# A transformer block on eight cores: four 256-wide opening blocks, token tiles loaded ahead of later masks, and part of the mask sums on ScalarE

## The edit

The opening has four blocks of 256 columns in place of five. Its order of work does the first two blocks over all 16 tiles, the second two tiles behind the first, and then the third and the fourth. GpSimd issues all token tiles behind the second block's weights; only the first eight mask pieces lie in token slots, and from the ninth on they go through the two buffers of `reg`. ScalarE sums mask pieces 4 to 11. The first block has a layout of its own on the host, with the two columns of ones in it, so that its halves are loaded as plain slices. In the middle, VectorE does tiles 2 and 3 ahead of the wait for the weights that it did between tiles 1 and 2 before, the squares of x are spread anew, and the transposes of tile 0 come one step earlier.

```diff
--- before.py
+++ after.py
@@ -31,8 +31,7 @@
 G1 = list(range(8, 16))
 BANKS = 8
-WIDTHS = [256, 256, 128, 128, 256]
-NARROW = len(WIDTHS)
+NARROW = 4
 C0W = NW + 2
...
@@ -105,21 +104,20 @@
 PACE = {2: (7, 11), 3: (7, 15), 4: (6, 11), 5: (6, 15), 6: (5, 11), 7: (5, 15)}
-NCA = 11
+NCA = 10
 NCB = 8
-FIRST = """k0 0.0 n0 1.0 n1 0.1 2.0 n2 1.1 3.0 n3 2.1 4.0 3.1 n4 5.0 4.1 n5 6.0 5.1 n6
-7.0 6.1 n7 8.0 7.1 n8 9.0 8.1 n9 9.1 0.2 1.2 2.2 10.0 3.2 n10 4.2 11.0 10.1 n11
-5.2 6.2 7.2 11.1 8.2 9.2 10.2 12.0 11.2 n12 0.3 13.0 12.1 n13 12.2 1.3 13.1 13.2
-2.3 3.3 4.3 5.3 6.3 7.3 8.3 9.3 10.3 11.3 14.0 12.3 n14 13.3 15.0 14.1 n15 14.2
-14.3 15.1 15.2 15.3 0.4 1.4 2.4 3.4 4.4 5.4 6.4 7.4 8.4 9.4 10.4 11.4 12.4 13.4
-14.4 15.4""".split()
-
-
-
-BEHIND = ({2: [0], 3: [1], 4: [2], 5: [3, 4], 6: [5], 7: [6, 7]},
+FIRST = """k0 0.0 n0 1.0 n1 2.0 3.0 n2 0.1 4.0 n3 1.1 5.0 n4 2.1 6.0 n5 3.1 7.0 n6 4.1 8.0
+n7 5.1 9.0 n8 6.1 10.0 n9 7.1 11.0 n10 8.1 12.0 n11 9.1 13.0 n12 10.1 14.0 n13
+11.1 15.0 n14 12.1 n15 13.1 14.1 15.1 0.2 1.2 2.2 3.2 4.2 5.2 6.2 7.2 8.2 9.2
+10.2 11.2 12.2 13.2 14.2 15.2 0.3 1.3 2.3 3.3 4.3 5.3 6.3 7.3 8.3 9.3 10.3 11.3
+12.3 13.3 14.3 15.3""".split()
+
+
+
+BEHIND = ({1: [0], 2: [1], 3: [2], 4: [3], 5: [4], 6: [5], 7: [6, 7]},
           {3: [8], 4: [9], 5: [10], 6: [11, 12], 7: [13], 8: [14], 9: [15]})
@@ -133,13 +131,13 @@
         else:
             yield "a", JA[int(c)], [int(t)]
-    for job in JA[5:10]:
+    for job in JA[4:9]:
         for sub in job.subs:
             yield "a", job, sub
-    for sub in JA[10].subs[:2]:
-        yield "a", JA[10], sub
+    for sub in JA[9].subs[:2]:
+        yield "a", JA[9], sub
     n = 0
-    for job in JA[10:]:
+    for job in JA[9:]:
         for sub in job.subs[-2:]:
@@ -255,25 +253,26 @@
-SQUARES = {136: [0, 1], 137: [2, 3], 138: [4], 139: [5], 141: [6], 142: [7],
...
-SQUARES_TH = {1: [22, 23, 24, 25], 2: [28, 29]}
+SQUARES = {121: [0, 1], 122: [2, 3], 123: [4], 124: [5], 125: [6, 7], 126: [8],
...
+SQUARES_TH = {2: [30, 31]}
...
@@ -390,7 +387,7 @@
     def mpiece(q):
-        if q < 16:
+        if q < 8:
             return xT[:, 8 * D + q * 2048:8 * D + (q + 1) * 2048]
...
@@ -470,39 +468,44 @@
+    def wait_mask(eng, q):
+
+        if 4 <= q < 12:
+            eng.wait_ge(c_ma, 2 * (q - 3))
+        else:
+            eng.wait_ge(c_mr, q + 1 if q < 4 else q - 7)
+
     with nc.Block() as block:
                 for q in range(q0, q0 + n):
-                    if q in (16, 17):
+                    if q in (8, 9):
                         g.wait_ge(c_wm, 1)
-                    if q >= 18:
-                        g.wait_ge(c_mr, q - 1)
+                    if q >= 10:
+                        wait_mask(g, q - 2)
                     g.dma_start(mpiece(q), mk[q // 8][:, (q % 8) * 2048:
                                                       (q % 8 + 1) * 2048]
-                                ).then_inc(s_me[q] if q < 16 else s_m[q % 2], 16)
+                                ).then_inc(s_me[q] if q < 8 else s_m[q % 2], 16)
             def token_rows(t):
-                if t >= 8:
-                    g.wait_ge(c_mr, 2 * (t - 8) + 2)
+                if 8 <= t < 12:
+                    wait_mask(g, 2 * (t - 8) + 1)
                 g.dma_start(slot(t), xp_ap[t * 128:(t + 1) * 128, :]
-                w, z = JA[c].nw, 32 * JA[c].n0
-                g.dma_start(wslot(c, 32 * w), wtn[:, z:z + 32 * w]).then_inc(s_n[c], 16)
+                g.dma_start(wslot(c), wtn[c - 1]).then_inc(s_n[c], 16)
                 elif before is not None:
-                    for e in ((2, 3) if before == 3 else (before,)):
-                        what, n = CNT.item_free[e]
-                        g.wait_ge(free_sem[what], n)
+                    what, n = CNT.item_free[before]
+                    g.wait_ge(free_sem[what], n)
                 g.dma_start(dst, src).then_inc(s_w[where], 16)
...
@@ -528,11 +531,8 @@
                 b_piece(j, 1)
             def first_half(h):
-                first = wslot(0).rearrange("p (k n) -> p k n", k=KC, n=C0W)
-                g.dma_start(first[:, 16 * h:16 * h + 16, 0:NW],
-                            wtn[:, 16 * h * NW:(16 * h + 16) * NW].rearrange(
-                                "p (k n) -> p k n", k=16, n=NW)
-                            ).then_inc(s_n[0] if h else s_wa, 16)
+                z = slice(16 * h * C0W, 16 * (h + 1) * C0W)
+                g.dma_start(wslot(0)[:, z], wt0[:, z]).then_inc(s_n[0] if h else s_wa, 16)
@@ -541,27 +541,19 @@
             token_rows(1)
             columns(1)
-            for t in range(2, 10):
+            for t in range(2, NT):
                 token_rows(t)
-            mask_of(8, 2)
+            mask_of(8, 4)
             columns(2)
-            token_rows(10)
-            token_rows(11)
-            mask_of(10, 2)
+            mask_of(12, 4)
             columns(3)
-            token_rows(12)
-            token_rows(13)
-            mask_of(12, 4)
-            columns(4)
-            token_rows(14)
-            token_rows(15)
             mask_of(16, 8)
+            a_piece(JA[4], 0)
+            a_piece(JA[4], 1)
+            mask_of(24, 8)
             a_piece(JA[5], 0)
-            a_piece(JA[5], 1)
-            mask_of(24, 8)
-            a_piece(JA[6], 0)
             made = 32
-            for j in range(6, len(JA)):
+            for j in range(5, len(JA)):
                 if made < NPIECE:
@@ -792,10 +784,25 @@
             tp = 0
             ev = 0
+            def mask_sums(q):
+
+                if q < 8:
+                    sc.wait_ge(s_me[q], 16)
+                else:
+                    sc.wait_ge(s_m[q % 2], 16 * (q // 2 - 3))
+                for b in range(2):
+                    n = 2 * (q - 4) + b
+                    if n:
+                        sc.wait_ge(c_ma, n)
+                    sc.activation(junk[:], mpiece(q)[:, 1024 * b:1024 * (b + 1)],
+                                  AF.Copy, accum_out=msum[:, 2 * q + b:2 * q + b + 1]
+                                  ).then_inc(c_ma, 1)
+
             def squares(n):
                 if n == 0:
+                    sc.wait_ge(c_ma, 16)
                     sc.wait_ge(c_nm, 1)
@@ -819,6 +826,10 @@
             d = 0
+            mask_sums(4)
+            mask_sums(5)
+            after = {1: [6, 7], CNT.mm_of["a", 0, 15]: [8, 9],
+                     CNT.mm_of["a", 0, 15] + 1: [10], CNT.mm_of["a", 0, 15] + 2: [11]}
             for kind, job, tiles in steps():
@@ -887,6 +898,8 @@
                         sc.wait_ge(c_ev, ev)
                         d += 1
+                        for q in after.get(m, []):
+                            mask_sums(q)
                         for n in SQUARES.get(m, []):
@@ -919,15 +932,19 @@
                 for q in range(q0, q0 + n):
-                    if q < 16:
+                    if q < 8:
                         v.wait_ge(s_me[q], 16)
                     else:
-                        v.wait_ge(s_m[q % 2], 16 * (q // 2 - 7))
+                        v.wait_ge(s_m[q % 2], 16 * (q // 2 - 3))
                     v.tensor_reduce(msum[:, 2 * q:2 * q + 2],
                                     AX.X, ALU.add).then_inc(c_mr, 1)
-                v.wait_ge(c_mr, q0 + n)
+                mask_set(q0, n)
+
+            def mask_set(q0, n):
+
+                wait_mask(v, q0 + n - 1)
                 vf(v.tensor_scalar(bm[:, 2 * q0:2 * (q0 + n)],
@@ -1206,46 +1223,32 @@
             vf(v.memset(S("i1", 0, 8), NEG_BIG))
             v.memset(ones[:], 1.0).then_inc(c_on, 1)
-            vf(v.memset(first[:, :, NW:C0W], 1.0))
             mask_of(0, 4)
             centred(0)
-            mask_of(4, 1)
             centred(1)
-            mask_of(5, 3)
+            mask_set(4, 4)
             masked(JA[1], 0)
-            for t in range(2, 9):
+            for t in range(2, NT):
                 centred(t)
-            mask_of(8, 1)
-            centred(9)
-            mask_of(9, 1)
+            mask_set(8, 4)
             masked(JA[2], 0)
-            centred(10)
-            mask_of(10, 1)
-            centred(11)
-            mask_of(11, 1)
+            mask_of(12, 4)
             masked(JA[3], 0)
-            centred(12)
-            mask_of(12, 1)
-            centred(13)
-            mask_of(13, 3)
-            masked(JA[4], 0)
-            centred(14)
-            centred(15)
             v.wait_ge(c_xs, NT)
             mask_of(16, 8)
+            masked(JA[4], 0)
+            masked(JA[4], 1)
+            mask_of(24, 8)
             masked(JA[5], 0)
-            masked(JA[5], 1)
-            mask_of(24, 8)
-            masked(JA[6], 0)
             mask_of(32, 8)
             made = 40
-            for j in range(6, 11):
+            for j in range(5, 10):
                 masked(JA[j], 1)
@@ -1254,24 +1257,24 @@
             between(0)
             rows(0)
-            masked(JA[11], 1)
             between(2)
             rows(1)
-            masked(JA[12], 0)
             between(3)
```

(40 more changed lines are left out.)

## The program it belongs to

```python
def attn(data, weight, mask):              # 4096 x 4096, mask in blocks of 32 x 32
    block_mask = mask.reshape(nb, 32, kb, 32).sum(axis=(1, 3)) > 0
    w_masked = weight * repeat(block_mask)
    return einsum('bsk,nk->bsn', data, w_masked)

def ffn(xf, base_W, gate_W, lora_A, lora_B):   # 28 experts, rank 8, top 2
    base = xf @ base_W.T
    gate_full = scatter(softmax(top2(xf @ gate_W.T)))
    h = einsum('nd,erd->ner', xf, lora_A) * (gate_full * 2.0)[:, :, None]
    return base + einsum('ner,eor->no', h, lora_B)

x = x + layernorm(attn(layernorm(x)))
x = x + layernorm(ffn(layernorm(x)))
```

## Where the time went without the edit

| what | value |
|---|---|
| time, median of 3 runs | 2119.75 us (2115.17 to 2452.86) |
| profiled execution: its time, and its span | 2118.25 us, 2116.7 us |
| span of the eight cores | 2085.3 to 2116.7 us |
| TensorE (PE) busy | 1946.6 us, 92% of the span |
| VectorE (DVE) busy | 779.7 us, 37% |
| ScalarE (ACT) busy | 524.5 us, 25% |
| chain that ended last | PE 75%, DMA 12%, DVE 7% |
| load of a weight half block (2048 KB), median to landing | 20.1 us |
| load of a mask piece (512 KB), median to landing | 7.3 us |

### One profiled run, no edit

How to read it: one execution, slowest core, us unless ns; L and a number is a source line. 1 busy time by engine, 2 the same in 40 slices (tenths; PEclk the granted TensorE clock), 3 DMA queues, 4 the chain that set the end, 5 groups by cost and what they waited for, 6 DMA issues and landing times.

```text
span 2116.7 us, 29074 instructions; the slowest of 8 cores (2085.3 to 2116.7 us)
## 1 busy us (share of the span) xinstructions
PE 1946.6 (92%) x11074; PEld 1026.0 (48%) x11074; DVE 779.7 (37%) x1551; ACT 524.5 (25%) x1433; POOL 84.2 (4%) x155
## 2 busy tenths in 40 slices
PE   0488889999999999968999998999999999999896
PEld 0377877444444444434474444444446444444342
DVE  5556444434044233767345654300005132100154
ACT  0012131111111133334324254221111111111144
POOL 2000000000010000000000000000000000000000
PEclk9799999999999999988999999999999999999998
DMA  9993939886388754798557898554424798749785
GB/s 133 171 173 59 168 62 155 146 149 124 54 153 145 167 152 150 185 229 205 160 113 195 213 232 211 117 102 82 84 58 125 194 237 226 191 86 204 189 282 210
DMA packets 90377, 332.94 MB, mean 157 GB/s; under 512 B 13824, under 2 KB 50688, under 8 KB 70016
## 3 DMA queue, kind: packets, MB, share of 16 engines
q0 software_dynamic: 25584, 167.45, 47.2%
q1 hardware_dynamic: 23184, 132.16, 17.9%
q10 hardware_dynamic: 41472, 31.48, 4.8%
HBM read 416.71 MB, written 81.79 MB: 236 GB/s over the span
## 4 chain that ended last, share of the span: by engine, by line
PE 75%; DMA 12%; DVE 7%; issue 3%; ACT 2%; ACTq 0%; DVEq 0%; POOL 0%; SPq 0%; POOLq 0%
PE ps L767 69%; DMA misc<-x 7%; PE ps L744 3%; DMA stga<-evs 2%; PE ps L779 2%; DMA ring<-bw 2%; DVE xT L1083 1%; DVE xT L1010 1%; DVE bst L1087 1%; ACT evs L870 1%; DVE misc L1079 1%; ACT ps L872 1%; DMA misc<-wtn 1%; PE ps L731 1%; ACT junk L803 0%
## 5 line engine op out<-in xcount | busy, mean ns | idle before, releaser
L767 PE MATMUL ps<-ring,xT 128*128 128x512 bf16 (+2 forms) x8576 | 1623.8, 350 | 59.1 <-DVE ring L947 31.1
L767 PEld LDWEIGHTS ps<-ring,xT 128*128 128x128 bf16 x8576 | 802.7, 99 | 850.5 <-issue 75.9
L870 ACT ACTIVATE evs<-ps 128x512 bf16<-128x512 f32 (+2 forms) x288 | 151.2, 525 | 1188.4 <-PE ps L767 573.4
L767 PE MATMUL ps<-misc,xT 128*128 128x257 bf16 (+1 forms) x1024 | 176.5, 333 | 10.8 <-DVE misc L989 10.6
L872 ACT ACTIVATE ps<-ps 128x512 f32<-128x512 f32 (+2 forms) x304 | 158.6, 522 | 0.0
L947 DVE TENSOR_SCALAR ring<-ring,bm 128x512 bf16<-128x512 bf16 (+1 forms) x264 | 74.4, 359 | 218.7 <-DMA ring<-wtw 217.7
L926 DVE TENSOR_REDUCE msum<-reg 128x2 f32<-128x2048 bf16 x48 | 109.1, 2284 | 104.0 <-DMA reg<-mk 104.0
L767 PEld LDWEIGHTS ps<-misc,xT 128*128 128x128 bf16 x1024 | 101.8, 100 | 81.1 <-issue 11.4
L1183 DVE TENSOR_SCALAR misc<-xT,sst 128x2048 f32<-128x2048 bf16 x16 | 20.5, 1283 | 265.8 <-DMA y<-misc 265.6
L1113 DVE COPY sst<-ps 128x28 f32<-128x28 f32 x16 | 3.0, 186 | 297.2 <-PE ps L744 297.2
L803 ACT ACTIVATE junk<-misc,sst 128x1024 bf16<-128x1024 f32 x64 | 73.5, 1149 | 147.8 <-DMA misc<-x 125.7
(11 more groups left out here) (104 smaller groups left out, 630.8 us busy)
## 6 DMA issues: line engine op xcount, KB each, us to landing
ring<-bw POOLq DMA_DIRECT2D x29, 2048.0 KB, 18.4
misc<-x SPq DMA_DIRECT2D x64, 512.0 KB, 8.7
ring<-wtw POOLq DMA_DIRECT2D x15, 2048.0 KB, 20.1
reg<-mk POOLq DMA_DIRECT2D x48, 512.0 KB, 7.3
y<-misc SPq DMA_DIRECT2D x24, 1024.0 KB, 11.7
xT<-xp POOLq DMA_DIRECT2D x16, 1024.0 KB, 60.1
xT<-stga SPq DMA_DIRECT2D x16, 1024.0 KB, 8.8
x1s<-xT SPq DMA_DIRECT2D x16, 1024.0 KB, 12.2
```

What stands on the lines that cost most here:

```text
L767: ins = pe.matmul(b[:, 0:ow], lhsT(t, k), w[:, (k - k0) * sw:(k - k0) * sw + ow], start=(k == 0), stop=(k == KC - 1 and not low))
L870: sc.activation(out, p, AF.Copy, accum_out=acol[:, col:col + 1])
```

## Measured

Run time went down by 0.55%.

The kernel after took 2108.45 us in the median, the kernel before 2119.52 us beside it: a ratio of 0.9945, with a 95% interval from 0.9928 to 0.9962. In a second series on another chip the ratio was 0.993 (0.9903 to 0.9956). The change gains 11 us where 53 us were forecast. Ratios leave out runs in which one die ran at a lower clock; the medians do not.

What follows compares the result with a forecast made beforehand. TensorE, busy for 92% of the span, was taken to bound the kernel; about 38 us from the opening and about 15 us from the middle summed to 53 us, giving 2067 us, with 2045 to 2100 as range.

Steps and rivals of the forecast that it cites:

- opening: waits for mean columns, second block's mask, centring: In the opening, about 38 us of TensorE's 46.4 us of waits (20.5, 15.1 and 10.8 us) were to go.
- opening: plain layout of the first block: At the start of the opening, loading the first weight block in plain layout was to save some 6 us.
- opening: new wait ahead of the third block: In the opening, third-block weights queued behind mask pieces that two buffers carry and ScalarE sums were to cost about 14 us.
- opening: smaller waits and lower clock: In the opening, about 8 us of smaller waits and lower clock were to go too.
- opening in all: The opening's terms together were to give about 38 us, passed on by the wide stage behind it.
- middle: In the middle, two tiles done earlier were to save about 15 us of 16.03 and 9.07 us waits behind VectorE and ScalarE.
- the time could end slower: ScalarE holds evictions for mask pieces and squares; third block waits 45 us, middle loses 30 more: about 2165 us; slower 0.03.
- The wide stage passes the opening's gain on: Behind the opening, the wide stage, bound by TensorE, was to pass on the opening's gain of about 38 us.

## Afterwards

### Why the prediction was right in direction and wrong in size

The main cause of the measured outcome: the kernel is 11 us faster because its opening is 12.7 us shorter (the 512-wide blocks start at 343.0 us in place of 355.7 us, on average over the cores), as TensorE's waits for the second block's mask and for centring went (26.0 us), and no more, because ScalarE works in order and its evictions, which TensorE needs, came to wait for DMA transfers: in the opening for the stores of earlier evictions, in the middle for rows of x. With twice the store slots the 512-wide blocks started 12.2 us sooner still, and without ScalarE's waits for rows of x the middle was 22.7 us shorter. With the new opening and the old middle the kernel had a ratio of 0.9921 to before, against 0.9945 and 0.993 with both: the middle gave nothing that the time shows.

The terms of the forecast, and what the profiles show in their place, as means over the eight cores (us gained; a minus is a loss):

| term | forecast | measured |
|---|---|---|
| opening: waits for mean columns, second block's mask, centring | 38 | 23.4 |
| opening: plain layout of the first block | 6 | 4.8 |
| opening: new wait ahead of the third block | -14 | -14.4 |
| opening: smaller waits and lower clock | 8 | 9.3 |
| opening: wait for a token tile | none | -10.4 |
| opening in all | 38 | 12.7 |
| middle | 15 | 2.3 |

**The opening, 38 us forecast, 12.7 us measured. The step that failed is the 38 of 46.4 us of waits that were to go.** Of three waits on the slowest core, for mean columns (20.5 us), for the second block's mask (15.1 us) and for centring (10.8 us), the last two went as said. The first stayed: 20.6 us before and 23.2 us after, on average over the cores. A mean column needs the eviction of its block, and an eviction needs a free slot among four for its store. The timeline of after, core 1, shows one round of it:

```profile
109.43 0.38 ACT L881 ACTIVATE evs<-ps 128x256 bf16<-128x256 f32 x1 [6.04 <-DMA stga<-evs]
...
115.88 0.38 ACT L881 ACTIVATE evs<-ps 128x256 bf16<-128x256 f32 x1 [5.58 <-DMA stga<-evs]
...
116.84 0.16 DVE L1015 COPY sst<-ps 128x1 f32<-128x1 f32 x1 [3.97 <-ACT ps L883]
...
118.07 0.22 PE L709 MATMUL ps<-misc,ones 128*128 128x128 bf16 x1 [2.67 <-DVE misc L1023]
```

ScalarE gets a slot every 6.5 us, VectorE and then TensorE wait behind it. The chain of after, core 5, 60 to 345 us (start us, us, what; `stga<-evs` is the store of an eviction, `ring<-wtn` the load of a narrow block's weights), names the stores themselves:

```profile
95.59 20.24 DMA stga<-evs
116.84 24.87 DMA stga<-evs
142.74 23.16 DMA stga<-evs
204.95 21.09 DMA ring<-wtn
```

A store of 64 KB held a slot for 20 to 25 us while the token loads kept the DMA share at 1.02. Most of that was a queue of four: the stores landed some 6.5 us apart, and between 173 and 198 us, after the last token tile had landed at 163.7 us, a store took 1.6 us. In the kernel before the stores between 60 and 170 us, 18 as here, took 13.5 us in the median, in after 19.8 us. With the stores so slow the new order made the eviction the limit: with eight slots in place of four and the same stores, the 512-wide blocks started 12.2 us sooner still, and the ratio fell to 0.9861. Whether the loads in one go or the other order of the blocks made the stores wait longer was not separated. The Trainium skill, page "DMA: Bandwidth & Descriptors", section "Issuing engines are not separate DMA queues", says that transfers of ScalarE, SyncE and GpSimd run on the same 16 DMA engines and interleave. The trace agrees: ScalarE's stores landed 6.5 us apart beside GpSimd's loads and took 1.6 us after them.

**A wait that was not foreseen.** TensorE stood 10.4 us on average until the third or fourth token tile had landed; the forecast put this at nothing. In the kernel before the third tile landed at 80.7 us on average, while TensorE still waited for the second block's mask (on the slowest core until 91.70 us), so that wait hid the load. With the mask on time, the load of the third tile, which landed at 76.1 us, was what TensorE waited for: part of the 15.1 us came back under another name.

**The wait ahead of the third block, 14 us forecast, was right:** 14.4 us on average. In the chain above its weights, issued behind mask pieces at 205 us, take 21.09 us.

**The first block's plain layout, 6 us forecast, was nearly right.** The block starts 4.8 us sooner, and with the layout put back the opening ended 4.5 us later. In the kernel before the layout alone gave nothing (a ratio of 0.9997): there the late tokens, waiting for VectorE's mask sums, went out at 207 us in place of 208 us. What is left of the opening's gain, some 8 us, belongs to the new order of loads, blocks and mask sums; these were not separated.

**Smaller waits and lower clock, 8 us forecast, were about right:** 6.4 us of short waits for evictions went, and TensorE's busy time in the opening fell by 2.9 us.

**The middle, 15 us forecast, 2.3 us in the profiles and nothing in the time.** The step that failed is the one by which tiles done earlier on VectorE would save TensorE's waits. They did end the wait for masked weights (12.2 us before, 0.4 us after, on average), but most of the first 32 squares of x now come earlier in ScalarE's order, while the weights of two halves are being loaded. The timeline of after, core 5:

```profile
833.13 1.15 ACT L810 ACTIVATE junk<-misc,sst 128x1024 bf16<-128x1024 f32 x1 [0.56 <-ACT ps L883]
...
852.59 1.15 ACT L810 ACTIVATE junk<-misc,sst 128x1024 bf16<-128x1024 f32 x1 [18.22 <-DMA misc<-x]
...
853.74 0.58 ACT L881 ACTIVATE evs<-ps 128x512 bf16<-128x512 f32 x1
...
855.16 9.29 PE L759 MATMUL ps<-ring,xT 128*128 128x512 bf16 x32 [8.43 <-ACT ps L883]
```

ScalarE stands 18.22 us for one row of x; the evictions behind it wait, and TensorE stops for want of a bank. The DMA issues of after, core 5, 820 to 880 us (count, KB each, median us to landing; `misc<-x` is a row of x, `ring<-wtw` half a block of weights):

```profile
misc<-x SPq DMA_DIRECT2D x8, 512.0 KB, 15.3
ring<-wtw POOLq DMA_DIRECT2D x2, 2048.0 KB, 21.3
```

The row of x that ScalarE waited for was issued at 830.4 us and landed at 852.5 us, beside weight loads that were under way from 828.2 to 848.6 us and from 842.0 to 864.2 us. Over all cores of after a row of x that met such a load took 19.2 us in the median, and the others 8.9 us. TensorE's waits in the middle were 20.9 us before and 18.6 us after, on average, under another name. With squares that read a resident tile in place of the rows, they were 1.3 us, and the stretch was 22.7 us shorter.

This is half of the way in which the forecast had said that the time could end slower: ScalarE did hold evictions back for its squares. It did not for mask pieces; the third block waited 14.4 us and not the 45 us named, and the middle lost nothing against before. The 2165 us given for that case do not follow from its two terms either: added to the forecast, 31 us more ahead of the third block and 45 us more in the middle make some 2143 us.

**"The wide stage passes the opening's gain on" was right up to the second layer.** The middle stretch was 702.5 us for 704.8 us, so the low-rank matmuls began 15.0 us sooner. Then the second layer took 8.2 us longer in these two executions (1032.0 for 1023.8 us); TensorE's waits for base weights rose from 6.1 to 10.3 us on average, which is 4.2 us of it. Whether the change caused this is not shown: the kernel before with the plain layout alone, whose second layer is that of before, took 1029.5 us for it on another chip. The mean of the cores fell by 7.1 us between the two profiles and the slowest core by 12.5 us; in the series on the other chip the mean of the eight cores' spans, over the runs that the ratio counts, fell from 2111.9 to 2099.5 us.

### What to carry to other kernels

Before a load is moved forward, ask which small transfers share the DMA engines with it: a buffer that was deep enough for its stores (four slots of 64 KB) can become the limit beside the loads. More slots do not speed the stores up (6.5 us from landing to landing with four and with eight); they help because the loads end, so cut the buffer into as many slots as that stretch needs, which is cheap where the bytes stay the same. Before a wait is counted as saved, look at what else would have to be ready at that moment: here a token tile that landed during the old wait became the next one. An engine that works in order should not wait for a load ahead of an eviction that TensorE needs; put the side work where its data has long landed, or on an engine that nobody waits for. A gain at the start is real only if what sets the end of the stage moves too: the plain layout's 4 to 5 us at the start were worth nothing in one order and 4.5 us in the other. The two repairs, more store slots and squares that do not wait, were not run together, and the second was run only with the sums of squares left out of the computation.

### What the runs showed of the hardware that was not expected

Beside token loads that kept the DMA share at 1.02, 64 KB stores of ScalarE landed some 6.5 us apart whether four or eight were under way, so that one took 20 to 25 us with four slots and up to 41.6 us with eight (core 5); after the last token tile had landed, a store took 1.6 us. Removing 17.3 us of TensorE's waits (18.6 to 1.3 us) shortened the stretch by 22.7 us: its busy time fell by 5.3 us as well, with the mean granted clock rising from 0.986 to 0.999. Around such a wait the granted clock of a 10 us stretch was 0.52, near the lower of its two levels, so a wait cost more than its own length here.
